# Maxima, their subtraction and scores of a small attention in diagonal 64x64 tiles

**Trace summary.** One profiled execution on the slowest core, in us unless ns is written; L12 is line 12 of the kernel. 1 busy time (PEld: TensorE's weight loads), 2 busy tenths in 40 slices (PEclk: granted clock), 3 DMA queues, 4 the chain that ended last, 5 costly groups with the idle time before them and its releaser, 6 DMA issues.

```text
span 212.0 us, 6642 instructions; the slowest of 8 cores (208.3 to 212.0 us)
## 1 busy us (share of the span) xinstructions
PE 186.6 (88%) x2642; PEld 160.7 (76%) x2642; DVE 162.7 (77%) x374; ACT 142.8 (67%) x345; POOL 119.3 (56%) x142
## 2 busy tenths in 40 slices
PE   6479978999999869899969995999699799969993
PEld 6379866788889758688859883888588588858782
DVE  0003898667679988999997699679989997999774
ACT  2013896928999979967974795479759956944230
POOL 8900364713223554576567877684777588454642
PEclk9859999999999999999997999799999999999998
DMA  6999400000002521000057500010010002000002
GB/s 118 252 313 327 173 0 3 3 3 0 3 0 82 220 81 74 0 5 5 2 165 257 203 0 3 0 53 6 0 53 3 0 0 54 3 3 0 5 3 56
DMA packets 4606, 13.40 MB, mean 63 GB/s; under 512 B 984, under 2 KB 1504, under 8 KB 4448
## 3 DMA queue, kind: packets, MB, share of 16 engines
q1 hardware_dynamic: 4144, 12.09, 18.1%
q10 hardware_dynamic: 432, 0.88, 1.9%
HBM read 12.67 MB, written 0.30 MB: 61 GB/s over the span
## 4 chain that ended last, share of the span: by engine, by line
PE 65%; DVE 11%; issue 9%; ACT 7%; DMA 5%; POOL 1%; ACTq 0%; POOLq 0%
PE bank L297 26%; PE bank L431 14%; PE bank L461 5%; DMA xpix<-in_pixels 5%; PE bank L416 4%; PE bank L449 4%; PE bank L369 4%; PE bank L429 4%; PE bank L571 3%; DVE rsum L957 2%; ACT QH L691 2%; DVE KP L932 2%; DVE KH L936 2%; DVE rowmax L944 2%; ACT L738 1%
## 5 line engine op out<-in xcount | busy, mean ns | idle before, releaser
L1238 POOL TENSOR_TENSOR maxdiag<-rowmax,ct 128x288 bf16<-128x288 f32 x72 | 48.3, 673 | 60.6 <-DVE rowmax L944 49.5
L752 ACT ACTIVATE probs<-bank 128x288 f32<-128x288 f32 x72 | 29.3, 407 | 30.5 <-PE bank L431 30.0
L431 PE MATMUL bank<-QH,KP 128*128 128x144 f32 x288 | 47.5, 288 | 0.0
L431 PEld LDWEIGHTS bank<-QH,KP 128*128 128x128 f32 x288 | 40.6, 192 | 0.1
L957 DVE RECIPROCAL rsum<-bank 128x144 f32<-128x144 f32 x36 | 37.7, 1047 | 1.3 <-PE bank L449 1.3
L944 DVE TENSOR_REDUCE rowmax<-bank 128x8 f32<-128x288 f32 x72 | 32.3, 451 | 7.6 <-PE bank L416 5.2
L691 ACT ACTIVATE QH<-qk,ct 128x288 f32<-128x288 f32 x72 | 34.2, 530 | 0.1
L416 PE MATMUL bank<-KH,QP 128*128 128x144 bf16 x144 | 21.0, 230 | 11.1 <-issue 10.5
L936 DVE TENSOR_SCALAR KH<-qk,ct 128x288 bf16<-128x288 f32 x72 | 29.4, 470 | 1.0 <-POOL qk L1193 0.7
L297 PE MATMUL bank<-x_hi,w_hi 128*128 128x288 f32 x84 | 29.0, 346 | 0.5 <-ACT sq L765 0.2
L1230 POOL TENSOR_TENSOR w_lo<-wx,w_hi 128x512 fp32r<-128x512 f32 x21 | 26.8, 1279 | 2.2 <-ACT w_hi L723 2.2
(11 more groups left out here) (124 smaller groups left out, 342.3 us busy)
## 6 DMA issues: line engine op xcount, KB each, us to landing
wx<-in_wqkv SPq DMA_DIRECT2D x8, 768.0 KB, 10.0
wo<-in_wout SPq DMA_DIRECT2D x8, 256.0 KB, 8.4
gate_all<-gate_dram SPq DMA_DIRECT2D x1, 1152.0 KB, 9.1
w<-in_w_attn SPq DMA_DIRECT2D x2, 512.0 KB, 12.1
xpix<-in_pixels ACTq DMA_DIRECT2D x1, 432.0 KB, 10.2
tokw<-in_tok_W SPq DMA_DIRECT2D x1, 384.0 KB, 8.6
ct<-in_table SPq DMA_DIRECT2D x1, 376.0 KB, 10.5
xpix<-in_pixels ACTq DMA_DIRECT2D x1, 288.0 KB, 5.6
```

Source lines behind the costliest of these rows:

```text
L431: last = mm(o[:, g * HT:(g + 1) * HT].rearrange("p (h t) -> p h t", t=T), KP[:, s % 2, g, n], QH[:, s % 2, g, :, image(n)], start=False, s ...
L752: act_f(probs[:, k // 2 % 2, n % 2], scb[k % 2][:, 0:NH * T].rearrange("p (h t) -> p h t", t=T), ACT.Exp, scale=HD ** -0.5)\
L1238: g_.tensor_tensor(maxdiag[:, k % 4], rowmax[:, k % 4].unsqueeze(2).to_broadcast([P, NH, T]), const("negdiag").unsqueeze(1).to_broadcast([ ...
```

**Timings so far.**

| What | Value |
|---|---|
| time, median of 3 | 214.82 us |
| the profiled execution's own time | 213.86 us |
| its span on the slowest core (core 3) | 212.0 us (cores: 208.3 to 212.0) |
| TensorE busy | 186.6 us (88%), 2642 matmul records |
| VectorE busy | 162.7 us (77%) |
| ScalarE busy | 142.8 us (67%) |
| GpSimd busy | 119.3 us (56%) |
| chain that ended last | PE 65%, DVE 11%, issue 9%, ACT 7%, DMA 5% |
| granted TensorE clock, mean of core 3 | 0.963 (core 0: 0.993) |
| granted clock, 109 to 116 us, and 131 to 135 us | 0.76 and 0.57 |
| granted clock, 135 to 149 us | 1.00 |

**Reference program.**

```python
h = patches @ W.T + b
h = h + attn(layernorm(h))            # rotary q, k; softmax(q k / 4) v; w_out
x = layernorm(h)                      # router on x gives a gate per token and expert
for e in range(8):
    q, k, v = (x @ w[e].T + b[e] for w, b in ((qW, qb), (kW, kb), (vW, vb)))   # 16 heads of 16
    p = softmax(q @ k.T * scale)
    acc = acc + ((p @ v) @ oW[e].T + ob[e]) * gate[e]
out = h + acc
```

**Change tried.** Maxima, subtraction and scores are each done in two tiles of 64 by 64, one per slot, on the diagonal of the array. So Q and K need no zeroed block-diagonal copies: QP becomes a plain bf16 cast QB (128 partitions at once), KP is gone, and the fp32 K is read where it was written (`kf`, now double-buffered). The maxima are subtracted with a stationary operand that repeats one column of `rowmax` 64 times by a stride of zero, and the constant `negdiag` moving, one matmul for each of 8 head groups and each slot. GpSimd's `spread_max` is replaced by a wait.

```diff
@@ maxima
                 for g in range(KC):
-                    last = mm(o[:, g * HT:(g + 1) * HT].rearrange("p (h t) -> p h t", t=T), QP[:, s % 2, g, n], KH[:, s % 2, g, :, image(n)],
-                              start=True, stop=True)
+                    for j in range(2):
+                        last = mm(o[slot(j), g * HT:(g + 1) * HT].rearrange("p (h t) -> p h t", t=T), QB[slot(j), s % 2, g, n],
+                                  KH[slot(j), s % 2, g, :, image(n)], start=True, stop=True)
@@ scores
-                wait(("maxdiag_ready", k + 1))
-                if k == 0:
-                    wait(("k_blocks_ready", 1))
+                wait(("max_ready", k + 1))
                 o = scb[k % 2]
-                mm(o[:, 0:NH * T], same_slot[:], maxdiag[:, k % 4].rearrange("p h t -> p (h t)"), start=True, stop=False)
+                for h_ in range(NH):
+                    for j in range(2):
+                        mm(o[slot(j), image(h_)], rowmax[slot(j), k % 4, h_:h_ + 1].to_broadcast([SLOT, SLOT]), negdiag[slot(j)],
+                           start=(h_ == 0), stop=False, skip_group_check=True)
                 for g in range(KC):
-                    last = mm(o[:, g * HT:(g + 1) * HT].rearrange("p (h t) -> p h t", t=T), KP[:, s % 2, g, n], QH[:, s % 2, g, :, image(n)],
-                              start=False, stop=(g == KC - 1))
+                    for j in range(2):
+                        last = mm(o[positions(j), g * HT:(g + 1) * HT].rearrange("p (h t) -> p h t", t=T), kf[slot(j), s % 2, g, image(n)],
+                                  QH[slot(j), s % 2, g, :, image(n)], start=False, stop=(g == KC - 1), skip_group_check=True)
@@ ScalarE, prepare_q
-                mask_q(s, k, (2 * part, 2 * part + 1))
-                last = act_f(*q_blocks(s, k, part), ACT.Copy)
+                last = mask_q(s, k, (2 * part, 2 * part + 1))
                 if part == 1:
-                    last.then_inc(S["q_prep"], 1)
+                    act_f(*q_cast(s, k), ACT.Copy).then_inc(S["q_prep"], 1)
@@ ScalarE, step 0
-            act.wait_ge(S["rope_ready"], 2)
-            for j in range(2):
-                last = act_f(*k_blocks(0, 0, j), ACT.Copy)
-            last.then_inc(S["k_blocks_ready"], 1)
@@ VectorE, prepare_k
-                src = qk[:, 1, chunks, tokens]
-                if (s, k) != (0, 0):
-                    for j in range(2):
-                        v.tensor_copy(*k_blocks(s, k, j))
+                src = kf[:, s % 2, chunks, tokens]
@@ GpSimd
-            def spread_max(s, n):
-                k = s * OWN + n
-                pool.wait_ge(S["max_ready"], k + 1)
-                if k >= 4:
-                    pool.wait_ge(S["score_done"], k - 3)
-                g_.tensor_tensor(maxdiag[:, k % 4], rowmax[:, k % 4].unsqueeze(2).to_broadcast([P, NH, T]),
-                                 const("negdiag").unsqueeze(1).to_broadcast([P, NH, T]), ALU.mult).then_inc(S["maxdiag_ready"], 1)
+            def pace(s, n):
+                pool.wait_ge(S["max_ready"], s * OWN + n + 1)
```

More of the change, by code:

```diff
@@ L56 @@
 _at = 0
-for _n, _w in (("ident", P), ("negdiag", T), ("hmask", HH), ("ones_slot", 32), ("same_slot", P), ("cos", T), ("sin", T),
+for _n, _w in (("ident", P), ("negdiag", T), ("hmask", HH), ("ones_slot", 32), ("cos", T), ("sin", T),
                ("iota", NE), ("eps", 1),
@@ L80, in constants @@
     put("ones_slot", valid[:, None] & (row[:, None] // SLOT == np.arange(32)[None] % 2))
-    put("same_slot", valid[:, None] & valid[None] & (row[:, None] // SLOT == row[None] // SLOT))
     theta = (1.0 / np.float32(10000.0) ** (np.arange(0, HD, 2, dtype=np.float32) / np.float32(HD))).astype(np.float32)
@@ L111, in build @@
         obias = const("o_bias").rearrange("p (e c) -> p e c", e=NE)
-        same_slot = sb("same_slot", [P, P], BF16)
         mean_d = sb("mean_d", [P, P])
@@ L142, in build @@
         rope_b = sb("rope_b", [P, UNITS, 2, KC, HALF])
-        qk = sb("qk", [P, 2, KC, TOK])
+        qf = sb("qf", [P, KC, TOK])
+        kf = sb("kf", [P, 2, KC, TOK])
         QH = sb("QH", [P, 2, KC, HH, TOK])
-        KP = sb("KP", [P, 2, KC, OWN, P])
         KH = sb("KH", [P, 2, KC, HH, TOK], BF16)
-        QP = sb("QP", [P, 2, KC, OWN, P], BF16)
+        QB = sb("QB", [P, 2, KC, OWN, SLOT], BF16)
         VT = sb("VT", [P, KC, PAIRS, 2 * SLOT])
         VP = sb("VP", [P, 2, OWN, NH, HD, 2])
-        rowmax = sb("rowmax", [P, 4, NH])
-        maxdiag = sb("maxdiag", [P, 4, NH, T], BF16)
+        rowmax = sb("rowmax", [P, 4, NH], BF16)
+        negdiag = sb("negdiag", [P, T], BF16)
         probs = sb("probs", [P, 2, 2, NH, T])
@@ L179, in build @@
             "w_hi_ready w_lo_ready x_hi_ready x_lo_ready wo_hi_ready wo_lo_ready o_hi_ready o_lo_ready "
-            "q_done q_kept q_prep q_blocks_ready k_blocks_ready k_done k_kept k_prep vt_done vt_ready v_done v_free_0 v_free_1 "
-            "max_mm max_ready maxdiag_ready score_done exp_done pv_done rsum_ready o_ready "
+            "q_done q_kept q_prep q_cast k_done k_kept k_prep vt_done vt_ready v_done v_free_0 v_free_1 "
+            "max_mm max_ready score_done exp_done pv_done rsum_ready o_ready "
             "out_done out_read out_added "
@@ L213, in build, with q_or_k, q_cast @@
         turn_bank = lambda s, u: proj[1] if (s, u) == (1, 0) else proj[u]
-        def q_blocks(s, k, j):
+        def q_or_k(s, t):
+            return kf[:, s % 2] if t else qf[:]
+        def q_cast(s, k):
             chunks, tokens, images = part_of(s, k)
[L218 to L223, removed]
+            return QB[:, s % 2, chunks, images, 0:T], qf[:, chunks, tokens].rearrange("p c (a t) -> p c a t", t=T)
         def turned_v(s, u, images):
@@ L410, in maxima @@
                 if s in (1, 2) and n == 0:
-                    wait(("q_blocks_ready", 2 * s))
+                    wait(("q_cast", s))
                 if k >= 2:
@@ L673, in keep_qk @@
                     act.wait_ge(S["q_prep"], s * UNITS)
-                    act.wait_ge(S["q_blocks_ready"], 2 if s == 2 else 4)
-                if t:
-                    act.wait_ge(S["k_prep"], n + 1 if s < 2 else (s - 1) * UNITS + UNITS)
+                    act.wait_ge(S["q_cast"], 1 if s == 2 else 2)
                 chunks, tokens, _ = part_of(s, k)
@@ L680, in keep_qk @@
                 for i, g in enumerate(range(chunks.start, chunks.stop)):
-                    last = act_f(qk[:, t, g, tokens], proj[t][:, i * width:(i + 1) * width], ACT.Identity,
+                    last = act_f(q_or_k(s, t)[:, g, tokens], proj[t][:, i * width:(i + 1) * width], ACT.Identity,
                                  bias=bias[:, s - 1, t, g:g + 1], scale=1.0)
@@ L690, in mask_q @@
                 for hh in heads:
-                    last = act_f(QH[:, s % 2, chunks, hh, tokens], qk[:, 0, chunks, tokens], ACT.Copy, scale=hmask[:, hh:hh + 1])
+                    last = act_f(QH[:, s % 2, chunks, hh, tokens], qf[:, chunks, tokens], ACT.Copy, scale=hmask[:, hh:hh + 1])
                 return last
             def prepare_q(s, k, part):
-                mask_q(s, k, (2 * part, 2 * part + 1))
-                last = act_f(*q_blocks(s, k, part), ACT.Copy)
+                last = mask_q(s, k, (2 * part, 2 * part + 1))
                 if part == 1:
-                    last.then_inc(S["q_prep"], 1)
+                    act_f(*q_cast(s, k), ACT.Copy).then_inc(S["q_prep"], 1)
             def keep_vt(s, k):
@@ L879, in _ @@
             dve.wait_ge(S["table_loaded"], 16)
-            v.tensor_copy(same_slot[:], const("same_slot")).then_inc(S["tiles_ready"], 1)
+            v.tensor_copy(negdiag[:], const("negdiag")).then_inc(S["tiles_ready"], 1)
             on_chunks = lambda a: a.unsqueeze(1).to_broadcast([P, KC, HALF])
@@ L941, in reduce_max @@
                 if k >= 4:
-                    dve.wait_ge(S["maxdiag_ready"], k - 3)
+                    dve.wait_ge(S["score_done"], k - 3)
                 dve.wait_ge(S["max_mm"], k + 1)
@@ L1182, in _ @@
             g_ = nc.gpsimd
-            g_.memset(QP[:].rearrange("p b g a n -> p (b g a n)").bitcast(F32), 0.0)
-            g_.memset(KP[:].rearrange("p b g a n -> p (b g a n)"), 0.0).then_inc(S["tiles_ready"], 1)
+            g_.memset(QB[:].rearrange("p b g a n -> p (b g a n)").bitcast(F32), 0.0).then_inc(S["tiles_ready"], 1)
             g_.memset(VT[:], 0.0).then_inc(S["tiles_ready"], 1)
@@ L1192, in add_rope @@
                 pool.wait_ge(S["rope_b_made"], 2 * u + t + 1)
-                g_.tensor_tensor(qk[:, t, :, half(u)], rope_a[:, u, t], rope_b[:, u, t], ALU.add).then_inc(S["rope_ready"], 1)
+                g_.tensor_tensor(q_or_k(0, t)[:, :, half(u)], rope_a[:, u, t], rope_b[:, u, t], ALU.add).then_inc(S["rope_ready"], 1)
             def router_gates():
@@ L1230, in split_w, with cast_q @@
                 g_.tensor_tensor(w_lo[:, t], wx[:, (s - 1) % WQ, t], w_hi[:, t], ALU.subtract).then_inc(S["w_lo_ready"], 1)
-            def spread_max(s, n):
```

(23 more changed lines are left out.)

**Outcome.** The edit cost 2.0% of the run time.

The changed kernel takes 219.25 us (median), beside 214.62 us for the kernel before on the same chip; one of its four runs was disturbed, and counts in that median but not in the ratio (the median of the other three is 218.9). The ratio is 1.0197 (95% interval 1.0131 to 1.0263): about 2% slower, where 211 us was forecast.

A forecast was written before the change was run, and what follows sets the result against it. TensorE was taken to set the pace of the expert steps, except for stops at most steps' first maxima. 214.8 - 18 saved + 15 added gave about 212 us; likeliest 211, range 202 to 229.

The forecast's parts named there:

- What is saved, 18 us: Whole kernel: 10.5 us of TensorE stops, 3.5 of half clock behind them, some 4 in the first two stages.
- the 2.56 us stop: Near 127 us, a step's first maxima wait for masked Q and K; claimed gone, VectorE 1.5 us shorter there.
- What is added, 15 us: TensorE, per image: subtraction 0.30 us against 0.12, scores and maxima 0.05 more; 0.23 over 60 to 72 images.
- The rival it feared, tiles that do not overlap: Scores and maxima double (+0.63 us), subtraction 0.40: about 262 us, half that loss 229; no chance of its own given.

**Why the prediction was wrong.**

**The main cause.** The change is slower because the subtraction of the maxima became 16 matmuls of 36 columns per image, 0.24 us of TensorE's time where one matmul of 288 columns took 0.12, at a point where TensorE now sets the pace. With two wide subtractions per image, which take the first group's maximum for all eight, and all else as in the changed kernel, the time was 207.23 us instead of 219.25; that alone turns 2% slower (ratio 1.0197) into 3.6% faster (0.9645). The second cause is the change between tiles and the full array for every image: 0.10 us on the way in, 0.19 us on the way out in front of a projection. The prediction had allowed for the first cost, and more than it took; what its sum lacked was the greater part of the second.

**The sum in three pieces, by runs.** By each run's ratio to the kernel before, times that kernel's 214.97 us: without the copies, on the full array, 8.6 us less (the time was 205.81 us). With tiles for maxima and scores, a wide subtraction in tiles and GpSimd's diagonals gone, 1.0 more than that (207.23). With the narrow subtractions 11.9 more again (219.25). Together that is some 4.2 us slower than before.

**What bounds the kernel: right.** The prediction said that TensorE sets the pace of the expert steps and stops at the first maxima of a step, for 10.5 us in all. Those stops are gone after the change, and TensorE's share of the chain went from 65% to 83%.

**What is saved, 18 us: right when all is added, not as the copies' own worth.** The removal of the copies alone gave 9.0 us and left 4.9 us of stops. One reason is that VectorE's masks of K, 470 ns each before, took 619 ns there, where GpSimd still made its diagonals (495 in the changed kernel, which has none): the prediction counted VectorE 1.5 us shorter at the 2.56 us stop, but the four masks in front of it took 3.25 us without the copies where they had taken 2.25. The rest of the stops went when TensorE's work grew into the waits: without copies and with the maxima alone in tiles they were 1.1 us. With the tiles kept and the copies and diagonals put back the kernel took 223.35 us, so beside the longer TensorE work they are worth 4.1. What was saved in all is only a remainder: the added TensorE work (19 to 22 us, below) and the 1.5 us stop, less the 4.6 by which the time rose, leave 16 to 19 us.

**What is added, 15 us: the step that failed.** It was "0.23 us, over 60 to 72 images some 15 us, all on TensorE". The 0.23 per image met the measured 0.24 by two errors that cancel, and it left a cost out:

- The subtraction was priced at 0.30 us and took 0.24, 0.12 more than before where 0.18 was taken.
- Maxima and scores were given 0.05 more and took 0.12 more: 0.10 of it is the entry into the tiles. The maxima's own columns cost no more; the first of them starts later.
- Coming out was not in the sum. A projection behind the scores takes 0.98 us instead of 0.79, because the first full-array weights are loaded 0.22 us after the last tile's, and not behind the products in flight. This holds for 3 slots of a step; in the others the values, which were narrow matmuls in the kernel before too, had already paid it (0.99 there on both sides). The output projection, in a fourth slot, comes 0.22 us late as well; there it shows as only 0.05 us (1.74 before, 1.79 after), as it had a gap of its own before.
- It said that 7 small loads and products per image become 24. The 7 are records and the 24 are calls; in records 7 became 28.

Per late step (one expert's attention, 8 images) that makes 8 times 0.24 and 3 times 0.19, 2.5 us. The kernel before had one stop of 1.68 us in such a step, and its maxima at half clock behind it, 0.14 us more: 18.65 + 2.5 - 1.8 is 19.35, and the late step after takes 19.40. Over the kernel these rows give 72 times 0.24, 17.3, and 8 steps of 0.57, 4.6: 22 us instead of 15, an upper figure, as the early steps leave TensorE waits to fill. TensorE's busy time grew by 15.5 us (186.6 to 202.1); the kernel before lost more of it to the lower clock (0.037 of 212 us against 0.021 of 216, 3.3 us), which makes an estimate of 19. So 4 to 7 us of TensorE's work were missing from the sum, and the 1.5 us stop inside the scores (below); the sum gave 212 us, 219.25 were measured.

A rule of the Trainium skill stands beside this: "TensorEngine Tiling (Array Packing)", Key Properties of the tiling modes, says that changing the tiling mode, and not just the tile, drains TensorE. The traces agree: with the maxima alone in tiles, the entry cost 0.10 us and the exit 0.11 in front of bf16 weights; in front of the projection's weights the exit cost 0.19; and in the changed kernel the maxima took 0.12 us, not 0.24, where they came right behind other work in tiles.

**The rival it feared, tiles that do not overlap: it did not happen.** The scores in eight tile records take 0.51 us where four on the full array took 0.49, and two tiles of 288 columns take 0.12.

**What to carry to other kernels.**

Count the matmuls and the changes of the array's shape, not only the columns: a matmul of 36 columns cost 12 to 15 ns here, where its columns alone are worth 7.5. Where one stationary operand can serve all groups, a constant that repeats can be made wide by a stride of zero in the moving operand; here that took one group's maximum for all eight, which gives up the guard that each group's own maximum is. Tiled work should cost less in long runs than in turns with full-array work; no run here was built that way, but maxima right behind other tiles took 0.12 us instead of 0.24. A copy that another engine makes is worth only the stops it causes on the pacing engine (9.0 us here, for copies that took 20.4 on VectorE alone), and less once the pacing engine's own work has grown (4.1): add the relief and the new work in the same step of the chain, not one after the other.

**What the runs showed of the hardware.**

- Two 64x64 tiles on the diagonal, writing the two halves of the partitions of one PSUM bank, run fully together: 288 columns each in 0.12 us, as one full-array matmul of 288. The Trainium skill, "TensorEngine Tiling (Array Packing)", PSUM Pressure, says that different row tiles cannot access the same bank at once; for these two tiles the measurement differs, and it decides.
- 16 narrow matmuls in two tiles go at 30 ns a pair with 64 stationary columns (0.24 us) and at 24 ns with 36 (0.19 us), against 15 ns of columns a pair by the wide run (0.12 us over 8 pairs). The same page, Instruction Overhead, gives about 60 cycles per matmul; at the granted 2.4 GHz an estimate from it is 25 ns, near the 24 ns and below the 30.
- More instructions brought a stop that no semaphore explains. The timeline of the kernel after has it between the fifth and the sixth of eight records of one image's scores:

```profile
116.30 0.54 PE L431 MATMUL bank<-QH,kf 64*36 64x144 f32 x5
118.33 0.44 PE L431 MATMUL bank<-QH,kf 64*36 64x144 f32 x3 [1.50 <-issue]
```

The instruction queue moved 0.54 MB there and 0.34 MB before; with two wide subtractions it moved 0.41 MB, and there was no such stop; with 36 stationary columns it moved 0.54 MB again, and one subtraction waited 2.4 us. The stop is not the same on all cores of the profiled execution: seven of the eight had one inside the scores, of 0.4 to 1.8 us. The DMA engines were busy 74% of the time from 114 to 118.3 us. A piece of TensorE's instructions that came late would fit all this; no run separated it from other causes.
